# A windowed-attention layer with its FFN: softmax kept in PSUM, transposes in pairs, and part of VectorE's subtractions on GpSimd

### What is the reference?

```python
def layer(x):                       # x: 1 x 1024 x 256, float32
    h = layernorm(x)
    q, k, v = (heads(h @ W) for W in (Wq, Wk, Wv))            # 16 heads of 128
    seen = (abs(qi - ki) < 32) | (qi < 16) | (ki < 16)
    scores = einsum('bhqd,bhkd->bhqk', q, k) * 128 ** -0.5 + where(seen, 0, -inf)
    x = x + merge(softmax(scores) @ v) @ Wo
    h = layernorm(x)
    return x + gelu(h @ ternary(w1).T + b1) @ ternary(w2).T + b2   # 256 -> 1024 -> 256
```

### What was edited?

1. The scores of four successive tiles lie in four PSUM banks (`sq`: the two score banks and two that only the layer norms' transposes used). Mask and least value, exp, high and low part all work in place on the bank; the SBUF tiles `ssc` and `pr` are gone. Scores of a tile now wait for the low part of the tile four before it.
2. One DMA transpose carries two tiles; `pt` has eight slots instead of four, and PV runs three steps behind instead of two.
3. K's low part is made on GpSimd, from a float32 copy `kf` that ScalarE makes beside the high part (two reads of the bank by ScalarE).
4. The outputs: ScalarE copies PV's bank as float32 (`of`) to SBUF in place of writing the high part, and GpSimd makes the high part and the low part from it.
5. The largest weight of the next head and its scales are worked out two or more steps earlier; those of the output weights come one phase earlier.

```diff
-        ssc = sb("ssc", [P, 2, KEYS])
-        pr = sb("pr", [P, 2, KEYS])
         ph = sb("ph", [P, 4, 2, 2 * P], F16)
-        pt = sb("pt", [P, 4, 2, 2 * P], F16)
+        pt = sb("pt", [P, ST, 2, 2 * P], F16)
         mask = sb("mask", [P, 3, KEYS])
...
-        wsgn = sb("wsgn", [P, 3])
+        kf = sb("kf", [P, 2, 512])
+        of = sb("of", [P, 2, 512])
...
+        sq = [ss[0], ss[1], tp[0], tp[1]]
+        bk = [pj[:, 0, :], pj[:, 1, :]]
...
+        NKV = 4
...
-        def turned(p, a, t):
-
-            return 16 * (p * 4 + a * 2 + t // 4)
-
-        LAG = 2
+        def turned(p, a):
+
+            return 16 * (p * 2 + a)
+
+        LAG = 3
 
...
             def turn(p, a, t):
 
                 n = unit(p, a, t)
-                sp.wait_ge(s_lo, n + 3)
+                sp.wait_ge(s_lo, n + 4)
                 sp.sem_inc(s_due[3], 1)
-                if n is not 0:
-                    sp.wait_ge(s_pv, n - 1)
+                if not (p is 0 and a == 0):
+                    sp.wait_ge(s_pv, n - 4)
                     sp.sem_inc(s_due[3], 1)
-                sp.dma_start_transpose(pt[:, t % 4, :, :].rearrange("p l (b q) -> p (l b) q", b=2),
-                                       ph[:, t % 4, :, :].rearrange("p l k -> p (l k)")).then_inc(s_pt[t % 4], 16)
+                sp.dma_start_transpose(pt[:, t:t + 2, :, :].rearrange("p t l (b q) -> p (t l b) q", b=2),
+                                       ph[:, t % 4:t % 4 + 2, :, :].rearrange("p t l k -> p (t l k)")
+                                       ).then_inc(s_pt[t // 2], 16)
 
             def phase(p, a, loads, projects):
                 for s in range(ST):
-                    if s + 1 < ST or projects:
-                        turn(*((p, a, s + 1) if s + 1 < ST else (p + a, 1 - a, 0)))
+                    if s % 2 == 0:
+                        turn(p, a, s)
...
+            def keylow(p, a, i):
+
+                pool.wait_ge(s_pjhi, blk(p, a, ORDER[a].index(f"K{i}")) + 1)
+                pool.sem_inc(s_due[1], 1)
+                w = k[:, 1 - a, :, i * 512:(i + 1) * 512]
+                nc.gpsimd.tensor_tensor(w[:, 1, :], kf[:, i, :], w[:, 0, :], ALU.subtract).then_inc(s_klo, 1)
+
+            def outputs(p, a, quad):
+
+                n = p * 4 + a * 2 + quad
+                pool.wait_ge(s_of, n + 1)
+                pool.sem_inc(s_due[1], 1)
+                lo = NG if quad == 0 else 0
+                o = ot[:, :, bass.ds(p * 2 + a, 1), quad * 512 + lo:(quad + 1) * 512].rearrange("p l a s -> p l (a s)")
+                nc.gpsimd.tensor_copy(o[:, 0, :], of[:, quad, lo:512]).then_inc(s_ohi, 1)
+                pool.wait_ge(s_ohi, n + 1)
+                pool.sem_inc(s_due[1], 1)
+                nc.gpsimd.tensor_tensor(o[:, 1, :], of[:, quad, lo:512], o[:, 0, :], ALU.subtract).then_inc(s_olo, 1)
+
+            def phase(p, a, work, projects=True):
+                if a == 1:
+                    globalnorm(p)
+                if projects:
+                    keylow(p, a, 0)
+                    keylow(p, a, 1)
+                if not (p is 0 and a == 0):
+                    outputs(p - 1 + a, 1 - a, 1)
+                work()
+                outputs(p, a, 0)
+
             firstvalues()
             split(1, 1, None)
-            with pool.Fori(0, LAST) as p:
-                split(p * 2 + 2, 0, blk(p, 0, 0))
-                globalnorm(p)
-                split(p * 2 + 3, 1, blk(p, 1, 0))
-
-            pool.wait_ge(s_womx, NPAIR + 4)
-            pool.wait_ge(s_wsp, NH)
-            outputweights(0)
-            outputweights(1)
-            globalnorm(LAST)
-            for i in range(2, WOP // 3):
-                outputweights(i)
+
+            def pair(p):
+                phase(p, 0, lambda: split(p * 2 + 2, 0, blk(p, 0, 0)))
+                phase(p, 1, lambda: split(p * 2 + 3, 1, blk(p, 1, 0)))
+
...
+                if name[0] == "K" and p is not None:
+                    if not (p is 0 and a == 1):
+                        act.wait_ge(s_klo, ks(p, 1 - a, i) - 1)
+                    nc.scalar.activation(kf[:, i, :], src, ACT.Copy).then_inc(s_kf, 1)
...
                 act.wait_ge(s_tt, n + 1)
                 if wait:
-                    act.wait_ge(s_lo, n + 1)
-                nc.scalar.activation(pr[:, b, :], ssc[:, b, :], ACT.Exp, bias=mn[:, b:b + 1], scale=-1.0,
-                                     accum_out=rs[:, b:b + 1]).then_inc(s_ex, 1)
+                    act.wait_ge(s_rc, n - 1)
+                nc.scalar.activation(sq[t % 4][:, 0:KEYS], sq[t % 4][:, 0:KEYS], ACT.Exp, bias=mn[:, b:b + 1],
+                                     scale=-1.0, accum_out=rs[:, b:b + 1]).then_inc(s_ex, 1)
 
             def high(p, a, t):
                 n = unit(p, a, t)
                 act.wait_ge(s_rc, n + 1)
-                if not (p is 0 and a == 0 and t < 4):
-                    act.wait_ge(s_pt[t % 4], turned(p, a, t))
-                nc.scalar.activation(ph[:, t % 4, 0, 0:KEYS], pr[:, t % 2, :], ACT.Copy,
+                if t % 2 == 0 and not (p is 0 and a == 0 and t < 4):
+                    act.wait_ge(s_pt[(t + 4) % ST // 2], turned(p, a) + (16 if t >= 4 else 0))
+                nc.scalar.activation(ph[:, t % 4, 0, 0:KEYS], sq[t % 4][:, 0:KEYS], ACT.Copy,
                                      scale=ri[:, t % 2:t % 2 + 1]).then_inc(s_hi, 1)
 
-            def ohi(p, a, quad):
+            def outcopy(p, a, quad):
                 act.wait_ge(s_pv, unit(p, a, quad * 4 + 4) + 2)
+                if not (p is 0 and a == 0):
+                    act.wait_ge(s_olo, p * 4 + a * 2 + quad + 1)
                 lo = NG if quad == 0 else 0
-                nc.scalar.activation(ot[:, 0, bass.ds(p * 2 + a, 1), quad * 512 + lo:(quad + 1) * 512]
-                                     .rearrange("p a s -> p (a s)"), oo[quad][:, lo:512], ACT.Copy).then_inc(s_ohi, 1)
+                nc.scalar.activation(of[:, quad, lo:512], oo[quad][:, lo:512], ACT.Copy).then_inc(s_of, 1)
 
...
-                V.tensor_tensor_reduce(out=ssc[:, b, :], in0=ss[b][:, 0:KEYS], in1=mask[:, var(t), :],
+                V.tensor_tensor_reduce(out=sq[t % 4][:, 0:KEYS], in0=sq[t % 4][:, 0:KEYS], in1=mask[:, var(t), :],
...
             def low(p, a, t):
                 n = unit(p, a, t)
                 dve.wait_ge(s_hi, n + 2)
-                V.scalar_tensor_tensor(ph[:, t % 4, 1, 0:KEYS], pr[:, t % 2, :], ri[:, t % 2:t % 2 + 1],
+                V.scalar_tensor_tensor(ph[:, t % 4, 1, 0:KEYS], sq[t % 4][:, 0:KEYS], ri[:, t % 2:t % 2 + 1],
                                        ph[:, t % 4, 0, 0:KEYS], ALU.mult, ALU.subtract).then_inc(s_lo, 1)
-
-            def olo(p, a, quad):
-                dve.wait_ge(s_ohi, p * 4 + a * 2 + quad + 1)
-                lo = NG if quad == 0 else 0
-                o = ot[:, :, bass.ds(p * 2 + a, 1), quad * 512 + lo:(quad + 1) * 512].rearrange("p l a s -> p l (a s)")
-                V.tensor_tensor(o[:, 1, :], oo[quad][:, lo:512], o[:, 0, :], ALU.subtract).then_inc(s_olo, 1)
 
...
-                    if s == 3:
+                    if s == 1:
                         prepares(2)
                         prepares(3)
                     if s + 2 == ST and follows:
                         dve.wait_ge(s_sc, p * 2 + a + 2)
-                    if s in (2, 4):
+                    if s in (0, 2):
 
                         dve.wait_ge(s_s, unit(p, a, s + 2) + 1)
-                        prepares(0 if s == 2 else 4)
+                        prepares(0 if s == 0 else 4)
                     if s + 2 < ST or follows:
                         least(*((p, a, s + 2) if s + 2 < ST else (p + a, 1 - a, s + 2 - ST)))
                     if s + 1 < ST or follows:
                         low(*((p, a, s + 1) if s + 1 < ST else (p + a, 1 - a, 0)))
-                    if s == 4:
+                    if s == 2:
                         prepares(5)
...
                     for name in ended(beside[s - 1]) if s else ():
+                        if name[0] == "K":
+                            continue
                         blocklo(p, a, names.index(name), name, 1 - a)
-                    if s == 2:
+                    if s == 0:
                         prepares(1)
-                    if s == 0 and splits:
-                        largest(a, p * 48 + 96)
-                    if not splits and a == 0:
-                        if s == 0:
-                            lastscales("o")
-                        elif s == 1:
-                            lastscales("m")
+                    if s == 5 and follows and (p is not LAST - 1 or a == 0) and p is not LAST:
+                        largest(1 - a, (p + a) * 48 + 96)
+                    if p is LAST - 1 and a == 1 and s in (5, 7):
+                        if s == 5:
+                            dve.wait_ge(s_wo, 48)
+                        lastscales("o" if s == 5 else "m")
                     if follows and s == 0:
                         scorescale(1 - a, p * 2 + a + 1)
```

(109 more changed lines are left out.)

25 lines of the change are left out of this document (10 added, 15 removed).

### Where does the old version spend its time?

How to read it: one execution, slowest core, us unless ns; L and a number is a source line. 1 busy time by engine, 2 the same in 40 slices (tenths; PEclk the granted TensorE clock), 3 DMA queues, 4 the chain that set the end, 5 groups by cost and what they waited for, 6 DMA issues and landing times.

```text
span 428.7 us, 12761 instructions
## 1 busy us (share of the span) xinstructions
PE 352.2 (82%) x4307; PEld 260.7 (61%) x4307; DVE 328.8 (77%) x1039; ACT 235.1 (55%) x611; POOL 118.0 (28%) x99
## 2 busy tenths in 40 slices
PE   0787899699888898888789889879785499998797
PEld 0364576567555665756476566657554388895266
DVE  6958888868888897888889787888899617935872
ACT  1446676656676566766766675766665410043750
POOL 3140522414041405214140522334079200112000
PEclk9999999989998999999999999999995579999999
DMA  8414553634344243434344343433332350000002
GB/s 256 125 29 110 93 111 69 110 73 98 82 106 105 56 106 80 99 77 108 77 99 105 83 98 64 109 78 61 79 68 47 64 197 2 0 2 0 2 24 75
DMA packets 99147, 34.59 MB, mean 81 GB/s; under 512 B 77232, under 2 KB 98864, under 8 KB 99120
## 3 DMA queue, kind: packets, MB, share of 16 engines
q1 hardware_dynamic: 98304, 33.85, 34.9%
q10 hardware_dynamic: 816, 0.39, 0.3%
HBM read 11.67 MB, written 1.05 MB: 30 GB/s over the span
## 4 chain that ended last, share of the span: by engine, by line
PE 25%; issue 21%; ACT 20%; DVE 18%; SPq 8%; DMA 5%; DVEq 2%; ACTq 1%
PE pj L1259 10%; SPq L325 4%; ACT pr L499 4%; PE pj L1067 3%; PE oo L1312 3%; DMA pt<-ph 3%; ACT ot L513 2%; ACT k L491 2%; DVE ri L735 2%; ACT q L491 2%; ACT ph L507 2%; DMA wst<-in_L_attn_Wv_dram 2%; PE pj L1119 2%; PE pj L1060 2%; ACT v L491 2%
## 5 line engine op out<-in xcount | busy, mean ns | idle before, releaser
L507 ACT ACTIVATE ph<-pr,ri 128x208 f16<-128x208 f32 x128 | 59.8, 467 | 101.5 <-DVE ri L735 101.5
L1060 PE MATMUL pj<-xT,wsp 128*128 128x512 f16 x384 | 96.2, 387 | 15.7 <-DVE v L716 6.9
L740 DVE SCALAR_TENSOR_TENSOR ph<-pr,ri,ph 128x208 f16<-128x208 f32 x128 | 63.0, 492 | 18.8 <-ACT ph L507 17.5
L1084 PEld LDWEIGHTS ss<-k,q 128*128 128x128 f16 x1152 | 57.5, 99 | 23.7 <-DVE mn L726 10.2
L386 POOL TENSOR_TENSOR wsc<-wst,rw 128x768 f32<-128x768 f32 x15 | 22.0, 1468 | 165.7 <-DVE invv L673 165.7
L1084 PE MATMUL ss<-k,q 128*128 128x128 f16 (+2 forms) x1152 | 62.8, 197 | 4.4 <-DVE mn L726 2.9
L1060 PEld LDWEIGHTS pj<-xT,wsp 128*128 128x128 f16 x384 | 34.0, 99 | 52.9 <-issue 8.3
L726 DVE CUSTOM_DVE_ANT_0 ssc<-ss,mask,sc 128x208 f32<-128x208 f32 x128 | 53.9, 422 | 15.0 <-PE ss L1084 14.4
L499 ACT ACTIVATE pr<-ssc,mn 128x208 f32<-128x208 f32 x128 | 58.6, 458 | 6.0 <-DVE mn L726 5.4
L1098 PE MATMUL oo<-pt,v 128*128 128x128 f16 (+1 forms) x384 | 43.5, 223 | 15.0 <-DMA pt<-ph 14.7
L1067 PE MATMUL pj<-wsp,xT 128*128 128x128 f16 x768 | 50.7, 225 | 1.6 <-DVE gmn L703 1.5
(11 more groups left out here) (142 smaller groups left out, 551.8 us busy)
## 6 DMA issues: line engine op xcount, KB each, us to landing
wo_st<-in_L_attn_Wo_dram SPq DMA_DIRECT2D x1, 2048.0 KB, 11.4
vext<-v SPq DMA_DIRECT2D x32, 64.0 KB, 2.0
pt<-ph SPq DMA_TRANSPOSE x128, 2.4
wst<-in_L_attn_Wk_dram SPq DMA_DIRECT2D x15, 128.0 KB, 2.2
wst<-in_L_attn_Wq_dram SPq DMA_DIRECT2D x15, 128.0 KB, 2.2
wst<-in_L_attn_Wv_dram SPq DMA_DIRECT2D x15, 128.0 KB, 2.5
vext<-v SPq DMA_DIRECT2D x32, 48.0 KB, 2.0
x_sb<-_attn_hidden_states_dram SPq DMA_DIRECT2D x2, 512.0 KB, 5.3
```

The lines of the kernel that those rows point to most:

```text
L507: nc.scalar.activation(ph[:, t % 4, 0, 0:KEYS], pr[:, t % 2, :], ACT.Copy, scale=ri[:, t % 2:t % 2 + 1]).then_inc(s_hi, 1)
L740: V.scalar_tensor_tensor(ph[:, t % 4, 1, 0:KEYS], pr[:, t % 2, :], ri[:, t % 2:t % 2 + 1], ph[:, t % 4, 0, 0:KEYS], ALU.mult, ALU.subtract ...
L1060: last = mm(pj[:, bank, :], wsp[:, a, lw, m, c, :], xT[:, c, lx, i * 512:(i + 1) * 512], start=n == 0, stop=n == len(passes) - 1)
L1084: last = mm(ss[t % 2][:, c:c + n], q[:, a, lq, c0:c0 + P], keys(lk), start=i == 0, stop=i == 2)
```

### How long did it take before?

| | |
|---|---|
| time, median of 3 runs | 427.49 us (426.43 to 430.36) |
| profiled execution: its own time, and its span | 430.48 us, 428.7 us |
| busy share: PE, PEld, DVE, ACT, POOL | 82%, 61%, 77%, 55%, 28% |
| mean granted TensorE clock | 0.96 |
| DMA moved | 34.59 MB, mean 81 GB/s |

### Faster or slower?

Change in run time: -4.5%.

| | before | after |
|---|---|---|
| time, median of 4 runs each | 426.96 us (424.66 to 430.36) | 408.09 us (406.16 to 408.94) |
| ratio | | 0.9545 (95% interval 0.947 to 0.9621) |
| span of the profiled execution | 428.7 us | 404.3 us |
| busy share: PE, PEld, DVE, ACT, POOL | 82%, 61%, 77%, 55%, 28% | 86%, 63%, 73%, 59%, 50% |

The account below looks back on a forecast made before the run. No engine alone sets the pace in the loop over heads; they wait in turn, notably for VectorE's crowded queue. Half of 52 us off VectorE gives 427.5 - 26 = 401.5, about 402 us, range 384 to 421.

Parts of the forecast that it names:

- VectorE's crowded queue: Loop over heads: engines wait for each other in turn, reciprocals sit in VectorE's queue; the change takes work from it.
- ScalarE's wait for VectorE's reciprocals: Loop over heads, kernel before: ScalarE's high parts waited 101.5 us in all for reciprocals in VectorE's queue.
- 52 us off VectorE: Loop over heads: 20.7 us from thirty K low parts, 21.9 from outputs' low parts, 9 from probability low parts in PSUM.
- 9 had been estimated: VectorE's 128 probability low parts: 0.42 us each from PSUM instead of 0.49 from SBUF, another 9 us saved.
- 28 us off ScalarE: Exp and high part from PSUM: about 0.35 us instead of 0.46, giving back 28 us on ScalarE.
- The 30 copies of K: ScalarE: 30 more copies of K cost some 17 us, against the 28 us given back.
- what the PSUM operand is worth: VectorE's probability low parts: reading PSUM estimated at 0.42 us instead of 0.49 from SBUF, 9 us over 128.
- 105 us: GpSimd in the loop: 30 subtractions and 32 pairs of copy and subtraction add 105 us, on an engine two thirds idle.
- only as a risk: Paired transposes: landing grows from 2.4 to 3.5 us or so; if 64 transposes each hold TensorE 1.1 us, 70 us lost.
- the step: PV runs one step of about 2.4 us later; the paired transposes' longer landing stays inside it.
- 26 us: Whole kernel: gain taken as half of VectorE's 52 us, since TensorE's matmul time leaves only 5 us of 40 idle.

### Why was the prediction right on the whole and wrong in its terms?

The forecast was 402 us, from 427.5, with a range of 384 to 421; the kernel took 408.09. Direction and range held; the gain was 18.9 us where 25.5 were forecast.

**The main cause.** Three parts of the change carry the gain together, and no one of them gives all of it. (1) VectorE's queue was relieved: with K's low parts and the outputs' parts put back on VectorE and ScalarE the changed kernel took 420.4 us. (2) Two tiles share a transpose: with a transpose for each tile the changed kernel took 418.4 us, and its DMA queue was then nearly full (idle only 2.2 us of 190 in wait for VectorE, where it had 53.7 us). (3) VectorE's low part of the probabilities reads PSUM, where it doesn't collide with GpSimd: with nothing changed but exp's output back in SBUF the kernel took 436.4 us, slower than the one before, and the low part 708 ns instead of 433. The depth of four banks is not among the causes: with two banks in place the kernel took 410.8 us, no measurable difference.

The three don't add up. The parts moved to GpSimd and nothing else took 416.4 us, about half of the gain. Paired transposes, with PV a step later and the earlier scales, took 431.9 us alone, no gain. Those two together, with the softmax through SBUF, took 437.5 us, slower than either. The softmax in PSUM was not tried alone, nor were the later PV and the earlier scales apart from the pairing.

**Right: VectorE's crowded queue set much of the pace.** The prediction named ScalarE's wait for VectorE's reciprocals as the sign of it, 101.5 us, and this wait fell to 66.2 us. The moved parts alone brought half of the gain, so the mechanism holds but isn't all.

**Mis-sized: 52 us off VectorE.** VectorE's busy time fell by 33.6 us. The moved work (42.6 us) went, and the low part shrank by 7.7 us where 9 had been estimated. But reading the accumulator behind the masked minimum now takes 139 ns instead of 80 (7.5 us in all), and the 3-by-3 scaling for the next head's scales took 657 ns instead of 217 (6.2 us): in seven rounds it ends 0.02 us after GpSimd's normalisation `ge`, at up to 1.09 us. It does so seven times as well with K's low parts and the outputs' parts back on VectorE and ScalarE, which points to its earlier place in the loop and not to GpSimd's added work.

**Mis-sized: 28 us off ScalarE.** The prediction took exp and the high part from PSUM at 0.35 us, estimated from a copy of 32 columns that took 0.18 us. They took 0.41 and 0.43 us, so 128 x (0.458 - 0.408 + 0.467 - 0.434) = 10.6 us came back. The 30 copies of K cost 17.7 us, as forecast. ScalarE ends busier, 240.3 us against 235.1, at 59% of the span.

**Missed: what the PSUM operand is worth.** The prediction priced it at the average of the kernel before, 0.49 against 0.42 us. That average hid collisions: most low parts took 0.43 us there and the worst 1.74. In the changed kernel, with GpSimd busy 203.1 us instead of 118.0, leaving the operand in SBUF cost 28 us (436.4 against 408.1). The moved parts on GpSimd were estimated at 105 us and taken as free because GpSimd was idle; they measured 90.4 us (34.6 + 19.3 + 36.5), and here were free only for instructions of VectorE that stayed out of GpSimd's way.

The Trainium skill, SBUF — State Buffer, "SBUF: two separate sides", has this rule: a VectorE instruction with two SBUF inputs and a GpSimd instruction that reads SBUF exclude each other to the end. The traces agree: with exp's output in SBUF, 50 of the 128 low parts started beside a running GpSimd instruction, took over 0.5 us and ended 0.23 us after it.

**Missed: pairing the transposes as a gain.** The prediction saw it only as a risk, at 3.5 us to land; it measured 3.1 us instead of 2.4, and TensorE's wait for transposes ahead of PV still fell from 14.7 to 6.7 us in all, so the longer landing stayed inside the step, as the prediction had it:

```profile
L1098 PE MATMUL oo<-pt,v 128*128 128x128 f16 (+1 forms) x384 | 43.5, 223 | 15.0 <-DMA pt<-ph 14.7
...
L1142 PE MATMUL oo<-pt,v 128*128 128x128 f16 (+1 forms) x384 | 43.1, 222 | 6.7 <-DMA pt<-ph 6.7
```

What pairing saves is the queue: issuing took 1.25 us for two tiles against 1.19 us for one.

**Luck: 26 us.** The forecast took half of 52 us. The seven pairs of heads gained 27.1 us in the two profiled executions, but that is four fifths of the 33.6 us by which VectorE's busy time fell, and pairing and the operand in PSUM earned a share of it that the sum had not counted. So the nearness is chance: the 52 us were too large and the half too small, and the two errors cancel.

**Missed: the ends.** The start lost 3.6 us, since TensorE waits 5.27 us for a weight's maximum that is now asked for before the weights have landed, and ahead of the output projection TensorE waits 4.11 us for GpSimd's last output parts. With three heads' output weights taken off GpSimd that wait went and another of 4.56 us, for a transpose, came in the last phase; at 406.4 us there was no measurable difference. A later first request was not tried.

**Open.** With only the parts moved and the softmax still through SBUF, the low part took 497 ns on average, hardly more than before, although GpSimd had the same added work as in the changed kernel with exp's output or the whole softmax through SBUF, where it took 708 and 714 ns. The traces show how: 20 of the 128 low parts took over 0.5 us there, against 51 in each of the other two. Those that started while a GpSimd instruction ran found 0.28 us of it left on average, against 0.59 us with only exp's output back in SBUF. So the rule is the same and the moments at which the two engines meet differ. Which part of the change sets these moments was not tried.

### What carries over to other kernels?

Before work goes to GpSimd, look at the longest, not the mean, duration of VectorE's instructions with two SBUF operands. Here the longest took 1.74 us and the median 0.43, and the timeline showed them ending just behind a GpSimd instruction; taking one operand from PSUM was then worth more (28 us) than the work moved (12 us), each put back alone. When one queue is relieved, look at the next in the chain before counting the gain; here it was the queue that issues the DMAs, in which a transpose of two tiles cost hardly more than one of one tile. And read a reordered loop at its first and last round too, where what it asks for earlier may not be there yet.

### What did the runs show of the hardware?

- A VectorE instruction with both operands in SBUF that started beside a running GpSimd instruction stood until that one ended: up to 1.91 us instead of 0.43, with its end 0.23 us behind. With one operand in PSUM, it took 0.43 us beside the same kind of GpSimd instruction.
- A DMA transpose of 128 by 512 float16 held the issuing queue 1.19 us and landed after 2.4 us; of 128 by 1,024, 1.25 us and 3.1 us.
- Reading VectorE's accumulator took 139 ns behind an instruction that wrote its result to PSUM, and 80 ns behind one that wrote to SBUF.
- ScalarE took 0.43 us for 208 columns from PSUM to SBUF where SBUF to SBUF took 0.47, a smaller difference than the 0.18 us of a 32-column copy from PSUM had suggested.
